# Issuing two DMA transposes per unit from ScalarE's queue instead of SyncE's

## What was changed

The function `transpose_n` leaves SyncE's program and is split in two functions in ScalarE's program. In iteration u, the transpose of `n_hi` stands behind the GELU of chunk 3, ahead of `leaky(u + 3)`; that of `n_lo` stands behind the bf16 copy of chunk 3. Ahead of the loop, both stand behind `n_high(0)`. The waits are the same.

```diff
-            def transpose_n(w):          # sync
-                if w >= 2:
-                    sp.wait_ge(s_f1, FC * (w - 1))
-                sp.wait_ge(s_nhi, w + 1)
-                sp.dma_start(nt_hi[w % 2][:].rearrange("p t k n -> p (t k) n"), n_hi[:], transpose=True)\
-                  .then_inc(s_nthi, 16)
-                sp.wait_ge(s_nlo, w + 1)
-                sp.dma_start(nt_lo[w % 2][:].rearrange("p t k n -> p (t k) n"), n_lo[:], transpose=True)\
-                  .then_inc(s_ntlo, 16)
...
-            transpose_n(0)
             load_adj(5)
...
-                if u + 1 < U:
-                    transpose_n(u + 1)
                 if layer(u - 2) == L - 1:
                     store_out(u - 2)
...
+            def transpose_n_high(w):     # scalar
+                if w >= 2:
+                    act.wait_ge(s_f1, FC * (w - 1))
+                act.wait_ge(s_nhi, w + 1)
+                act.dma_start(nt_hi[w % 2][:].rearrange("p t k n -> p (t k) n"), n_hi[:], transpose=True)\
+                   .then_inc(s_nthi, 16)
+
+            def transpose_n_low(w):
+                act.wait_ge(s_nlo, w + 1)
+                act.dma_start(nt_lo[w % 2][:].rearrange("p t k n -> p (t k) n"), n_lo[:], transpose=True)\
+                   .then_inc(s_ntlo, 16)
...
             n_high(0)
+            transpose_n_high(0)
+            transpose_n_low(0)
             store_mask(2)
             p_high(1)
...
                 gelu(u, 3)
+                if mid:
+                    transpose_n_high(u + 1)
                 if front:
                     leaky(u + 3)
                 g_high(u, 3)
+                if mid:
+                    transpose_n_low(u + 1)
                 if mask_:
                     store_mask(u + 4)
                 gelu(u, 4)
```

## The program it belongs to

```python
for l in range(3):
    si = x @ attn_w[l, :d]; sj = x @ attn_w[l, d:]
    scores = leaky(si[:, :, None] + sj[:, None, :] + attn_b[l])      # slope 0.2
    attn = softmax(where(mask, scores, -inf))
    agg = einsum('bij,bjd->bid', attn, x)
    h = layernorm(x + agg, g1[l], beta1[l])
    ff = gelu(h @ W1[l] + b1[l]) @ W2[l] + b2[l]                     # 256 -> 1024 -> 256
    x = layernorm(h + ff, g2[l], beta2[l])
out = layernorm(x_in + x)
```

## The kernel as it stood

| what | value |
|---|---|
| median time | 1294.67 us (1293.47 to 1294.81) |
| profiled execution, its own time / span | 1294.78 us / 1293.0 us |
| PE (TensorE) busy | 1229.6 us, 95% |
| DVE (VectorE) busy | 1109.4 us, 86% |
| ACT (ScalarE) busy | 1028.5 us, 80% |
| POOL (GpSimd) busy | 781.9 us, 60% |
| chain that ended last | PE 86%, POOL 5%, DVE 4%, ACT 2% |
| DMA transposes | 48 of `n_hi`, 48 of `n_lo`, median 3.2 us to landing |

### Profiler output for the unedited kernel

The page is one execution under the profiler, slowest core; times in us unless marked ns, Lnnn a source line. Parts: engine busy times, 40 slices in busy tenths (PEclk is TensorE's granted clock), DMA queues, the critical chain, the costliest instruction groups (busy, mean ns, idle before and its releaser), DMA issues.

```text
span 1293.0 us, 25254 instructions
## 1 busy us (share of the span) xinstructions
PE 1229.6 (95%) x8736; PEld 872.9 (68%) x8736; DVE 1109.4 (86%) x3322; ACT 1028.5 (80%) x1847; POOL 781.9 (60%) x621
## 2 busy tenths in 40 slices
PE   4879999999999999999999999999999999999993
PEld 3646666767667777776776776777677677667762
DVE  7769999999988888888888888888899999997755
ACT  4377887888788888878888888888889998998763
POOL 2426576556646646655664665566577767767753
PEclk9689999999999999999999999999999999999997
DMA  8822332243121212111111212211232233222311
GB/s 283 243 58 74 82 75 58 72 87 72 33 38 38 26 34 42 25 34 31 37 25 34 42 26 34 41 26 42 50 75 79 78 74 72 79 59 63 82 50 66
DMA packets 151952, 82.00 MB, mean 63 GB/s; under 512 B 108176, under 2 KB 144016, under 8 KB 151824
## 3 DMA queue, kind: packets, MB, share of 16 engines
q1 hardware_dynamic: 149520, 76.19, 25.2%
q10 hardware_dynamic: 2304, 4.20, 1.0%
HBM read 42.62 MB, written 12.58 MB: 43 GB/s over the span
## 4 chain that ended last, share of the span: by engine, by line
PE 86%; POOL 5%; DVE 4%; ACT 2%; issue 2%; DMA 1%; ACTq 0%; SPq 0%; POOLq 0%; DVEq 0%
PE f_bank L390 36%; PE f_bank L378 35%; PE xb L365 9%; PE xb L354 3%; PE s_bank L344 2%; PE f_bank L399 1%; POOL nrm L892 1%; POOL nrm L887 1%; POOL rs L876 1%; POOL x_lo L907 1%; POOL w_lo L911 1%; DVE x_store L738 1%; DVE mask L641 1%; DVE g_lo L727 1%; DMA attn_b_row<-in_L_gnn_attn_b 1%
## 5 line engine op out<-in xcount | busy, mean ns | idle before, releaser
L390 PE MATMUL f_bank<-w_hi,g_hi 128*128 128x256 bf16 x1536 | 418.6, 273 | 8.1 <-DVE x_store L733 3.1
L390 PE MATMUL f_bank<-w_lo,g_hi 128*128 128x256 bf16 x1536 | 418.6, 273 | 0.0
L390 PE MATMUL f_bank<-w_hi,g_lo 128*128 128x256 bf16 x1536 | 418.6, 273 | 0.0
L887 POOL TENSOR_TENSOR nrm<-nrm,g_row 128x1024 f32<-128x1024 f32 x48 | 113.8, 2371 | 341.0 <-DVE n_lo L721 341.0
L521 ACT ACTIVATE g_hi<-f_bank 128x512 bf16<-128x512 f32 x384 | 227.8, 593 | 108.2 <-PE f_bank L390 104.7
L513 ACT ACTIVATE f_bank<-f_bank,b_col 128x512 f32<-128x512 f32 x384 | 252.4, 657 | 76.6 <-PE f_bank L378 71.3
L378 PE MATMUL f_bank<-nt_hi,w_hi 128*128 128x512 f16 x768 | 293.0, 382 | 12.2 <-DVE g_lo L727 11.9
L378 PE MATMUL f_bank<-nt_lo,w_hi 128*128 128x512 f16 x768 | 292.9, 381 | 0.0
L378 PE MATMUL f_bank<-nt_hi,w_lo 128*128 128x512 f16 x768 | 292.9, 381 | 0.0
L727 DVE TENSOR_TENSOR g_lo<-f_bank,g_hi 128x512 bf16<-128x512 f32 x384 | 260.3, 678 | 25.7 <-ACT g_hi L521 24.6
L630 DVE SCALAR_TENSOR_TENSOR junk<-x_store,attn_row 128x256 f32<-128x256 f32 x384 | 239.1, 678 | 8.6 <-DMA attn_b_row<-in_L_gnn_attn_b 8.6
(11 more groups left out here) (66 smaller groups left out, 2111.8 us busy)
## 6 DMA issues: line engine op xcount, KB each, us to landing
x_store<-in_x SPq DMA_DIRECT2D x16, 512.0 KB, 5.0
stage<-in_adj SPq DMA_DIRECT2D x16, 512.0 KB, 3.9
mask<-mask_store SPq DMA_DIRECT2D x32, 256.0 KB, 2.7
stage<-in_x SPq DMA_DIRECT2D x16, 512.0 KB, 3.9
out<-stage SPq DMA_DIRECT2D x16, 512.0 KB, 2.9
x_store<-in_L_gnn_W SPq DMA_DIRECT2D x6, 1024.0 KB, 12.0
mask_store<-mask ACTq DMA_DIRECT2D x16, 256.0 KB, 3.3
g_row<-in_L_gnn_g SPq DMA_DIRECT2D x2, 384.0 KB, 11.6
```

The costliest lines, as they stand in the source:

```text
L390: mm = pe.matmul(f2_bank[:, t, :], a[q % 3][:, t * P:(t + 1) * P], b[:, l, c, :], start=(c == 0 and i == 0 and t % 2 == 0), stop=(c == FC ...
L887: pool.tensor_tensor(b, b, across(g1_row, layer(u)), ALU.mult).then_inc(s_hb1, 1)
```

## A guess before measuring

The prediction took TensorE to bound the kernel (95% busy, 86% of the chain of waits). With nothing added in the loop and 0.8 us ahead of it, 1294.7 + 0.8 = 1295.5 us, range 1292.5 to 1304 us.

## On the chip

Run time stayed within half a per cent, up by 0.16%.

The changed kernel takes 1296.34 us (median of 16 runs, 1295.25 to 1297.52); timed beside it, the kernel before takes 1294.26 us (16 runs, 1293.21 to 1296.19). The ratio is 1.0016, with a 95% interval of 1.0009 to 1.0024: some 2 us slower, clear of noise and inside the prediction's band of 0.2%.

The account below looks back on a forecast made before the run.

Parts of the forecast that it names:

- the prediction's band of 0.2%: Whole kernel: time within 0.2% of the kernel before, chance 0.52; faster by over 0.2% 0.13, slower 0.35.
- That the loop would not move: Loop: leaky ReLU 0.8 us later plus 0.1 us, taken up by 1.2 us of ScalarE idling; steady state unchanged.
- That SyncE gains nothing that TensorE waits for: SyncE: moving 2.5 us of issuing per unit off it frees nothing TensorE waits for; no gain.
- The allowance ahead of the loop: Ahead of the loop: issues delay the second unit's copy by up to 2.5 us, VectorE hides most; 0.8 us allowed.
- its slower rival: First issue stays 6.4 us, some 5 us lost; last layer loses 0.3 us in 16 units: 1305 us; slower, chance 0.35.
- What VectorE hides: Ahead of the loop: VectorE, busy with the row maximum, hides most of the copy's delay of up to 2.5 us.

## Afterwards

### Why the prediction was right, and which term was too small

**The main cause.** The 2 us are lost once, ahead of the loop. The two transposes of the first unit hold ScalarE's sequencer for 1.41 + 4.17 us, and a mask store behind them for 0.59 us; the copy of the second unit's attention probabilities, which stands behind all three, starts 6.4 us late. TensorE, which was busy with other products until about 46 us, then stands idle for 2.90 us, and the loop's first matmul comes at 58.62 instead of 56.48 us. With only the first unit's pair on ScalarE the kernel took 1296.96 us (ratio 1.0024); with only the loop's 47 pairs on ScalarE, 1293.23 us (0.9996); with all on ScalarE but the first pair behind that copy, 1293.48 us (0.9997). The size is less certain than the place: the median times differ by 2.1 us with all pairs moved and by 3.1 us with the first pair alone, and the traces by 2.14 us, or 3.35 us when they are counted from an equal start.

**That the loop would not move: right, and shown.** The prediction said that some 0.9 us of issuing per unit stops ScalarE, and set against that 1.2 us in which ScalarE waits for TensorE in the same iteration. In an iteration of the second layer, from the GELU of chunk 3 to that of chunk 4 takes 813.93 - 811.26 = 2.67 us before and 816.74 - 813.11 = 3.63 us after: 0.96 us lost. To the GELU of chunk 6 it is 824.08 - 811.26 = 12.82 us before and 825.93 - 813.11 = 12.82 us after: all given back. The period stays 25.04 us. In the first layer, where a mask store queues behind the transposes, the same stretch grows from 2.67 to 316.77 - 312.25 = 4.52 us, 1.85 us more than before. The prediction had left this out; it was absorbed too.

**That SyncE gains nothing that TensorE waits for: right.** With the first pair back on SyncE its first issue again took 6.35 us there, and the kernel took 1293.23 us, no more than with that pair behind the copy on ScalarE (1293.48 us).

**The allowance ahead of the loop: right in kind, too small in size.** The step that failed is the one that let the two issues delay the copy by up to 2.5 us, with most of it hidden by VectorE, and allowed 0.8 us for the rest. The issues took 5.6 us, not 2.5, and the copy was 6.4 us late; the kernel lost 2.1 us. The trace before already had a 6.42 us issue for the first transpose, at 41.7 us, when the DMA engines were full (360 GB/s in 40 to 48 us). The prediction used it only for its slower rival. In that rival the first issue stays long; measured, it was the second (4.17 us), and the last layer, which the rival also charged, lost nothing: the whole loop took 1236.3 us, against 1236.5 us before.

What VectorE hides was judged rightly. VectorE was busy with `n_lo` and a row maximum until 43.26 us and then waited 4.30 us for the copy, so it hid some 2 of the 6.4 us; TensorE's own products, at the lower clock level (granted 0.50), hid another 1.4 us, and 2.90 us were left. With the second issue at 1.36 us the copy was 3.57 us late and TensorE did not wait for it at all. By that run, 2.5 us of delay would have cost nothing. The 0.8 us were not worked out from any row, so it is in part luck that the total came within 0.9 us of the measured one; that the loop added nothing to it was worked out.

**Why the issue was long.** With the loads of W2 for the later layers (2 MB, issued by SyncE) held back until the transposes had landed, the second issue took 1.36 us instead of 4.17 us and the kernel 1293.72 us (1.0002). So these loads stretch it. By which mechanism an issue waits for transfers of another queue, the runs don't show. The Trainium skill ("DMA: Bandwidth & Descriptors", Issuing engines are not separate DMA queues) says that transfers of all issuing engines run on the same 16 DMA engines, and that issuing from several engines only saves the sequencer's time to initiate them, usually small beside the transfer. The traces fit the first half: the transposes land in a median of 3.1 to 3.2 us on either queue, and loads issued by SyncE stretch an issue on ScalarE. Against the second half stands what the change did with that time: it put it on the sequencer of the engine that was needed, and 1.25 us of issuing for a transfer that lands after 3.1 us, or 4.17 us ahead of the loop, are not small.

### What to carry to other kernels

The issue of a DMA occupied the queue in which it stood, and beside heavy loads for several times its usual length; price it by the longest instance at that place (here 6.42 and 4.17 us), not by the median (1.25 us). In a steady loop an engine off the critical path can absorb such issues as long as its idle time behind them in the same iteration covers them. The work ahead of the loop has to be read separately: there, put an issue behind whatever the next stage waits for, or keep it on a queue that has nothing else to do.

### What was not expected

ScalarE's delay made VectorE's work shorter: its products for the attention scores fell from 239.1 to 211.0 us in all, mean 678 to 604 ns. Where the loop's transposes were back on SyncE the mean was 677 ns. VectorE's timelines, first of before and then of after, show the one long instance per iteration:

```profile
817.46 2.56 DVE L630 SCALAR_TENSOR_TENSOR junk<-x_store,attn_row 128x256 f32<-128x256 f32 x1
```

```profile
818.36 1.23 DVE L692 TENSOR_TENSOR pt_lo<-xb,pt_hi 128x1024 f16<-128x1024 f32 x1 [0.73 <-ACT pt_hi L473]
819.50 2.20 DVE L635 SCALAR_TENSOR_TENSOR junk<-x_store,attn_row 128x256 f32<-128x256 f32 x1
```

The long product ends just behind a GpSimd addition, which ran from 817.20 to 819.74 us before and from 819.06 to 821.42 us after; the others take 0.41 us. VectorE now waits 0.73 us for `pt_hi` first, so less of the blocked time falls on the product. The Trainium skill ("SBUF — State Buffer", SBUF: two separate sides) describes the port pair that VectorE and GpSimd share as an exclusive lock, held for a whole instruction, also between a VectorE operation with two SBUF inputs and a GpSimd operation that reads SBUF; the trace agrees with it, as both products and additions here are of that kind. VectorE has idle time there, and the time did not change.

Also unexpected: the clock gave and took some us around the start of the loop. With the issues behind the copy the loop's first matmul came at 54.98 us, with the W2 loads held back at 56.55 us, yet both spans are 1291.2 us. The early start came from the clock itself: TensorE's last products of beta1 with W1 took 3.73 us there (granted 0.86 in 40 to 44 us) and 6.83 us in the others (granted 0.50), and TensorE then waited 1.59 us for the copy's low part. In the first 8 us of the loop the granted clock was 0.69 in the one and 0.88 in the other, a mix of its two levels; in both, TensorE had waited 4.18 us for VectorE just before. The rows give the stretch and its length, the busy times of TensorE, its weight loads, VectorE, ScalarE and GpSimd with their counts, the granted clock, the DMA share and GB/s:

```profile
54.98:62.98 8.00, 8.00 (x29) 3.30 (x28) 4.67 (x14) 5.11 (x9) 4.95 (x3) 0.69 0.04 15
```

```profile
56.55:64.55 8.00, 7.14 (x33) 3.26 (x32) 4.68 (x14) 5.44 (x9) 4.97 (x3) 0.88 0.01 3
```

Before and after the change it was 0.75 and 0.72 in these 8 us, so the clock explains little of the measured difference. It does explain part of what some variants won: with the first pair back on SyncE it was 0.87, and of the 3.6 us by which that span is shorter than the changed kernel's (1291.3 against 1294.9 us), 2.5 us lie ahead of the loop (first matmul at 56.13 against 58.62 us) and 1.1 us in it. What sets the clock there was not tried.
